# Bias rows seeded into PSUM by ScalarE, with new engine orders, in a graph-attention kernel

## What was changed

- The tenth matmul of each biased product goes. ScalarE copies the bias row into the bank first (a `seed_` stage), and the nine matmuls add to what is there. `value_self` gets its bias that way too, and GpSimd's addition goes. Once at the start, four matmuls of zeros write the four banks.
- The orders of all four engines are new. They reach over pairs: a word with `-` belongs to the pair before. GpSimd gets its own list.
- `val_r` gets its own buffer in place of sharing `proj`'s; `scores` and `probsT` become one buffer for each stream. `junk` moves into `probsT`, and `xT` loads into `work` (for the first pair, `x_in`) in place of a buffer of its own.
- The result is stored by SyncE's queue in place of GpSimd's.

```diff
     "pe": """
-        turn/in/0 context/3/1 project/0/0/0 project/0/0/1 project/0/0/2 value/0/0/0 score/0/0/0
-        turn/in/1 score/0/0/1 value/0/0/1 project/0/1/0 project/0/1/1 context/0/0 project/0/1/2 value/0/1/0
-        score/0/1/0 turn/0/0 score/0/1/1 value/0/1/1 project/1/0/0 project/1/0/1 context/0/1
-        project/1/0/2 value/1/0/0 score/1/0/0 turn/0/1 score/1/0/1 value/1/0/1 project/1/1/0
-        project/1/1/1 context/1/0 project/1/1/2 value/1/1/0 score/1/1/0 score/1/1/1 turn/1/0 value/1/1/1
-        score/2/0 context/1/1 value_right/2/0/0 value_left/2/0/0 value_left/2/0/1 turn_probs/2/0
-        value_right/2/0/1 value_self/2/0/0 context/2/0 turn/1/1 value_self/2/0/1 score/2/1 value_left/2/1/0
-        value_left/2/1/1 value_right/2/1/0 value_self/2/1/1 turn/2/0 value_right/2/1/1 value_self/2/1/0
-        turn_probs/2/1 score/3/0 context/2/1 value_left/3/0/0 value_left/3/0/1 value_right/3/0/0 turn/2/1
-        value_right/3/0/1 value_self/3/0/0 value_self/3/0/1 turn_probs/3/0 score/3/1 context/3/0
-        value_left/3/1/0 value_left/3/1/1 value_right/3/1/1 value_right/3/1/0 value_self/3/1/1 turn_probs/3/1
-        value_self/3/1/0
+        context/2/0- value_self/2/1/1- value_self/2/1/0- value_left/2/1/0- value_right/2/1/0- turn/2/0-
+        score/2/1- value_right/2/1/1- value_left/2/1/1- value_left/3/0/0- turn_probs/2/1- score/3/0-
+        context/2/1- value_self/3/0/0- value_right/3/0/0- value_right/3/0/1- turn/2/1- value_left/3/0/1-
+        value_self/3/0/1- score/3/1- turn_probs/3/0- value_self/3/1/1- context/3/0- value_left/3/1/1-
+        value_right/3/1/1- project/0/0/1 value_left/3/1/0- turn_probs/3/1- project/0/0/2 value_right/3/1/0-
+        project/0/0/0 value_self/3/1/0- score/0/0/0 value/0/0/0 context/3/1- value/0/0/1 score/0/0/1 value/0/1/1
+        project/0/1/1 context/0/0 project/0/1/2 project/0/1/0 turn/0/0 value/0/1/0 score/0/1/0 score/0/1/1
+        project/1/0/0 project/1/0/2 context/0/1 project/1/0/1 value/1/0/1 turn/0/1 score/1/0/0 score/1/0/1
+        value/1/0/0 project/1/1/0 context/1/0 project/1/1/1 project/1/1/2 value/1/1/0 score/1/1/0 score/1/1/1
+        turn/1/0 value/1/1/1 score/2/0 context/1/1 value_right/2/0/0 value_self/2/0/0 value_left/2/0/1
+        value_right/2/0/1 turn_probs/2/0 value_left/2/0/0 value_self/2/0/1 turn/1/1
...
-        bias_pair = sb("bias_pair", [P, D], F32R)
-        self_rows = sb("self_rows", [P, 2, D])
-        pick = sb("pick", [P, NBIAS, P], F32R)
-        pick_f = sb("pick_f", [2 * NBIAS, NBIAS])
-        half_sel = sb("half_sel", [2 * NBIAS, 1])
+        bias_rows = sb("bias_rows", [P, NBIAS, D])
...
-        proj = sb("proj", [P, 2, 6 * S + 8], F32R)
-        scores = sb("scores", [P, ROWS, S])
-        probsT = sb("probsT", [P, 2, 6 * P], F32R)
-
-        bias_f = scores[:, :, :].rearrange("p r j -> p (r j)")[0:2 * NBIAS, 0:D]
-        bias_neg = probsT[0:2 * NBIAS, 0, 0:D]
+        proj = sb("proj", [P, 2, 6 * S], F32R)
+        val_r = sb("val_r", [P, 2, ROWS, VW], F32R)
 
         per = range(STREAMS)
+        scores = [sb(f"scores{s}", [P, ROWS, S]) for s in per]
+        probsT = [sb(f"probsT{s}", [P, 2, 6 * P], F32R) for s in per]
         arena = sb("arena", [P, 2 * STREAMS, ROWS * D])
...
-        xT_in = [sb(f"xT_in{s}", [P, KC * S]) for s in per]
         x_mid = [sb(f"x_mid{s}", [P, ROWS, D]) for s in per]
-        small = [sb(f"small{s}", [P, 64]) for s in per]
-        junk = sb("junk", [P, ROWS, P])
-
-        val_r = proj[:, :, 0:ROWS * VW].rearrange("p h (r v) -> p h r v", r=ROWS)
...
+        def xT_at(s, i):
+
+            return work[s] if i else x_in[s][:, :, :].rearrange("p r d -> p (r d)")
...
             def load_xT(s, i):
-                sp.dma_start(xT_in[s].rearrange("p (k r) -> p k r", k=KC), xT_d[i, s].rearrange("k p r -> p k r"))\
+                if i:
+                    sp.wait_ge(turn_filled, TURN_AT[i - 1, (TURN_PROBS, LAYERS - 1, s, 0)] + 1)
+                sp.dma_start(xT_at(s, i).rearrange("p (k r) -> p k r", k=KC), xT_d[i, s].rearrange("k p r -> p k r"))\
                   .then_inc(xT_loaded[s], 16)
...
+            def store(s, i):
+                sp.wait_ge(y_ready[s], i + 1)
+                sp.dma_start(out_d[i, s].rearrange("r p d -> p r d"), z[s][:, :, :]).then_inc(y_stored[s], 16)
...
             for i in range(1, PAIRS):
-                for s in per:
-                    sp.wait_ge(xT_split[s], i)
-                    load_xT(s, i)
                 for s in per:
                     sp.wait_ge(resid_used[s], i)
                     load_x(s, i)
                 for s in per:
                     sp.wait_ge(adj_used[s], 2 * i)
                     load_adj(s, i)
+                    load_xT(s, i)
+                for s in per:
+                    store(s, i - 1)
+            for s in per:
+                store(s, PAIRS - 1)
+            for s in per:
+                sp.wait_ge(y_stored[s], 16 * PAIRS)
...
-            def values(i, item, w, bias=None):
+            def values(i, item, w):
+
                 _, l, s, r = item
                 featured(i, item)
-                out = bank(i, item)
-                product(out[:, 0:D],
-                        [features(s, k, tile(r)) + weight(w, k, slice(0, D)) for k in range(KC)]
-                        + ([] if bias is None else [(pick[:, bias, :], bias_pair[:, :])])).then_inc(gemm_filled, 1)
+                pe.wait_ge(seeded, SEED_AT[i, item] + 1)
+                out = gemm_ps[GEMM_AT[i, item] % GEMM_BANKS]
+                product(out[:, 0:D], [features(s, k, tile(r)) + weight(w, k, slice(0, D)) for k in range(KC)],
+                        fresh=False).then_inc(gemm_filled, 1)
...
+            pe.wait_ge(bits_set, 1)
+            for b in range(GEMM_BANKS):
+
+                zeros = hT[1][:, 0, :, :].rearrange("p k r -> p (k r)")
+                last = nc.tensor.matmul(gemm_ps[b][:, :], zeros[:, 0:P], zeros[:, 0:BANK], start=True, stop=True)
+            last.then_inc(bits_set, 1)
...
+            def seed(i, item):
+
+                k = GEMM_AT[i, item]
+                if i == 0:
+                    act.wait_ge(bias_loaded, 16 if item[1] == 0 else 32)
+                if k >= GEMM_BANKS:
+                    act.wait_ge(gemm_free[k % GEMM_BANKS], k // GEMM_BANKS)
+                nc.scalar.copy(gemm_ps[k % GEMM_BANKS][:, 0:D], bias_rows[:, SEEDED[item[0]](item[1]), :])\
+                  .then_inc(seeded, 1)
...
-                    dve.wait_ge(self_ready, i * SELF_N + SELF_AT[(SELF, l, s, r)] + 1)
+                    released(dve, i, (SELF, l, s, r))
...
-                    if stage == SELF:
-                        released(pool, now, item)
-                        gp.tensor_tensor(z[s][:, g, :], z[s][:, g, :], self_rows[:, l - 2, :],
-                                         ALU.add).then_inc(self_ready, 1)
-                    if stage == FINISH and l == 3:
-                        pool.wait_ge(y_ready[s], now + 1)
-                        gp.dma_start(out_d[now, s].rearrange("r p d -> p r d"), z[s][:, :, :]).then_inc(y_stored[s], 16)
```

More of the change, by code:

```diff
@@ L66 @@
[L66 to L70, removed]
@@ new lines @@
+        value_right/3/1/0- turn_probs/3/1- project/0/0/0 score/0/0/0 value/0/0/0 turn/in/1 merge/3/1-
+        score/0/0/1 value/0/0/1 attend/0/0 norm/3/1- context/0/0 value/0/1/1 norm/0/0 resid/3/1- stats/3/1-
+        project/0/1/1 project/0/1/2 project/0/1/0 turn/0/0 score/0/1/0 value/0/1/0 score/0/1/1 attend/0/1
+        project/1/0/0 context/0/1 project/1/0/2 norm/0/1 project/1/0/1 score/1/0/0 value/1/0/1 turn/0/1
+        score/1/0/1 value/1/0/0 attend/1/0 project/1/1/0 context/1/0 norm/1/0 project/1/1/1 resid/1/0
@@ new lines @@
+        project/1/1/2 stats/1/0 finish/1/0 value/1/1/0 score/1/1/0 score/1/1/1 turn/1/0 value/1/1/1 attend/1/1
+        score/2/0 context/1/1 norm/1/1 value_right/2/0/0 resid/1/1 mask/2/0 stats/1/1 value_left/2/0/1
+        turn_probs/2/0 finish/1/1 value_left/2/0/0 value_right/2/0/1 turn/1/1 merge/2/0 value_left/2/1/0
+    """,
+    "pool": """
+        attend/1/0- context/1/0- stats/1/0- context/1/1- stats/1/1- attend/1/1- merge/2/0- merge/2/1- merge/3/0-
+        stats/3/0- merge/3/1- context/0/0 stats/3/1- context/0/1
@@ L81, in stage_of, with ahead @@
 def stage_of(word):
-    stage, layer, stream, part = (word.split("/") + ["0"])[:4]
+    stage, layer, stream, part = (word.rstrip("+-").split("/") + ["0"])[:4]
     return stage, -1 if layer == "in" else int(layer), int(stream), int(part)
-TAKES = {engine: [stage_of(word) for word in text.split()] for engine, text in PROGRAMS.items()}
-CARRIED = [(FINISH, LAYERS - 1, 0, 0)] + [(k, LAYERS - 1, 1, 0) for k in (CONTEXT, MERGE, NORM, RESID, STATS, FINISH)]
+def ahead(word):
+    return {"+": 1, "-": -1}.get(word[-1], 0)
+TAKES = {engine: [(ahead(word), stage_of(word)) for word in text.split()] for engine, text in PROGRAMS.items()}
 NW = 12
@@ L91, with written_out, split @@
 AHEAD = 2 * KC
-def first_order(order):
```

(208 more changed lines are left out.)

356 lines of the change are left out of this document (111 added, 245 removed).

## What the kernel has to compute

```python
for l in range(2):                                   # layers 0, 1
    m_left, m_right = h @ W_left[l].T, h @ W_right[l].T
    u = u_left * adj_tri + u_left * diag_mask + u_right * adj_tri.T   # u_x = h m_x^T / sqrt(H)
    delta = exp(u) * adj
    attention = delta / (delta.sum(2) + 1e-10)
    h = relu(layer_norm(attention @ (h @ W_lin[l].T + b_lin[l]), ln_a[l], ln_b[l]))
x = layernorm(x + h)
for l in range(2):                                   # layers 2, 3
    a = softmax(h @ h.T / sqrt(D)) * adj
    attn = a / (a.sum(-1) + 1e-10)
    ctx = (attn * upper) @ (h @ wl.T + bl) + diag(attn) * (h @ ws.T + bs) + (attn * lower) @ (h @ wr.T + br)
    h = relu(layer_norm(ctx) * g + beta)
x = layernorm(x + h)
```

## The kernel as it stood

| | before |
|---|---|
| median of three runs | 2142.45 us |
| profiled execution | 2142.8 us, span 2141.1 us |
| TensorE matmul (PE) busy | 2090.4 us (98%), 13632 matmuls |
| TensorE weight load (PEld) busy | 2057.1 us (96%) |
| VectorE (DVE) busy | 1505.6 us (70%) |
| ScalarE (ACT) busy | 852.4 us (40%) |
| GpSimd (POOL) busy | 379.2 us (18%) |
| load of one graph's xT, issue to landing | 3.2 us (median of 32) |
| chain that ended last | PE 90%, DVE 6%, issue 2%, ACT 1% |

### One profiled run, no edit

How to read it: one execution, slowest core, us unless ns; L and a number is a source line. 1 busy time by engine, 2 the same in 40 slices (tenths; PEclk the granted TensorE clock), 3 DMA queues, 4 the chain that set the end, 5 groups by cost and what they waited for, 6 DMA issues and landing times.

```text
span 2141.1 us, 36493 instructions
## 1 busy us (share of the span) xinstructions
PE 2090.4 (98%) x13632; PEld 2057.1 (96%) x13632; DVE 1505.6 (70%) x4207; ACT 852.4 (40%) x1797; POOL 379.2 (18%) x592
## 2 busy tenths in 40 slices
PE   7999999999999999999999999999999999999997
PEld 7999999999999999999999999999999999999997
DVE  7767677776777767677676776767767676676776
ACT  5443433434433344333433434343343433434333
POOL 0121111211121111121211212111121211212112
PEclk9999999999999999999999999999999999999998
DMA  6110010100101001010100101001010010100000
GB/s 204 42 45 23 23 45 16 53 16 23 45 16 53 16 26 42 16 53 23 31 31 15 60 16 38 23 16 60 16 45 23 23 45 16 45 23 23 30 1 15
DMA packets 57148, 73.54 MB, mean 34 GB/s; under 512 B 3840, under 2 KB 54288, under 8 KB 56976
## 3 DMA queue, kind: packets, MB, share of 16 engines
q1 hardware_dynamic: 53392, 58.63, 8.8%
q0 software_dynamic: 3584, 12.58, 1.6%
HBM read 58.62 MB, written 12.58 MB: 33 GB/s over the span
## 4 chain that ended last, share of the span: by engine, by line
PE 90%; DVE 6%; issue 2%; ACT 1%; DMA 0%; POOL 0%; SPq 0%; DVEq 0%; ACTq 0%
PE gemm_ps L361 69%; PE ctx_ps L361 16%; PE turn_ps L461 3%; PE turn_ps L447 2%; DVE small L776 1%; DVE proj L681 1%; DVE arena L827 1%; DVE arena L813 1%; DVE val L681 1%; DVE arena L838 1%; DVE small L780 0%; DVE x_mid L801 0%; DVE scores L725 0%; DMA x_mid<-w_dram 0%; DVE scores L732 0%
## 5 line engine op out<-in xcount | busy, mean ns | idle before, releaser
L361 PE MATMUL gemm_ps<-w_hi,hT 128*128 128x384 f32 x3072 | 874.3, 339 | 0.1
L361 PEld LDWEIGHTS gemm_ps<-w_hi,hT 128*128 128x128 f32 x3072 | 563.0, 188 | 0.3 <-DVE w_lo L672 0.3
L361 PE MATMUL gemm_ps<-w_lo,hT 128*128 128x384 f32 x1536 | 516.4, 336 | 0.0
L361 PE MATMUL gemm_ps<-hT,w_hi 128*128 128x256 f32 x2304 | 415.4, 282 | 11.7 <-DVE hT L690 11.6
L361 PEld LDWEIGHTS gemm_ps<-hT,w_hi 128*128 128x128 f32 x2304 | 361.0, 189 | 12.3 <-issue 10.5
L548 ACT CAST proj<-gemm_ps 128x512 fp32r<-128x512 f32 (+1 forms) x320 | 175.1, 547 | 422.3 <-PE gemm_ps L361 422.3
L996 POOL TENSOR_TENSOR small<-small,exps 128x2 f32<-128x2 f32 x192 | 150.7, 785 | 1057.9 <-DVE small L795 456.4
L361 PE MATMUL gemm_ps<-hT,w_lo 128*128 128x256 f32 x1152 | 324.4, 282 | 0.0
L361 PEld LDWEIGHTS gemm_ps<-w_lo,hT 128*128 128x128 f32 x1536 | 288.9, 188 | 0.0
L361 PE MATMUL ctx_ps<-val,probsT 128*128 128x386 f32 x1344 | 280.8, 340 | 1.3 <-issue 0.7
L681 DVE TENSOR_TENSOR proj<-gemm_ps,proj 128x512 fp32r<-128x512 f32 (+1 forms) x320 | 201.0, 632 | 76.3 <-ACT proj L548 76.3
(11 more groups left out here) (97 smaller groups left out, 2542.4 us busy)
## 6 DMA issues: line engine op xcount, KB each, us to landing
xT_in<-xT_dram SPq DMA_DIRECT2D x32, 384.0 KB, 3.2
x_in<-x_dram SPq DMA_DIRECT2D x32, 384.0 KB, 3.1
out_dram<-arena POOLq DMA_DIRECT2D x32, 384.0 KB, 2.9
adj<-adj_dram SPq DMA_DIRECT2D x32, 256.0 KB, 2.7
adjT<-adjT_dram SPq DMA_DIRECT2D x32, 256.0 KB, 3.1
sym<-adjT_dram SPq DMA_DIRECT2D x32, 256.0 KB, 3.7
x_mid<-w_dram SPq DMA_DIRECT2D x28, 192.0 KB, 2.4
arena<-w_dram SPq DMA_DIRECT2D x8, 192.0 KB, 3.7
```

Of the source, the lines that this page charges most:

```text
L361: ins = nc.tensor.matmul(out, st, mv, start=(done == 0), stop=(done == len(first + last) - 1))
```

## Timing with the edit

Run time went down by 2.7%.

The kernel after the change takes 2085.53 us (median of four runs, 2084.92 to 2086.19) beside 2142.54 us for the kernel before on the same chip: a ratio of 0.9734, 95% interval 0.9717 to 0.9751. It is 57 us faster; 80 were forecast, and the time lies above the range.

What follows compares the result with a forecast made beforehand. The prediction took TensorE to bound the kernel from end to end: 2142 us less 66 for the removed matmuls gave 2076, less 14 for the new orders gave 2062 us, range 2046 to 2082.

Steps and rivals of the forecast that it cites:

- TensorE bounds the kernel from end to end, and only two of its waits recur: TensorE, whole kernel: busy 98% of the span; once a pair it waits for x_mid (12.1 us in all) and proj (10.5).
- The tenth matmul costs 0.173 us, not its record of 0.34: Biased products on TensorE: by the distance of starts, each removed matmul is worth 0.173 us, its record overlapping its neighbours.
- 24 x 16 x 0.173 = 66 us, all of it on the path: TensorE, 24 biased products in each of 16 pairs: removing the tenth matmuls takes the time from 2142 to 2076 us.
- ScalarE's copies are 0.48 us each and cause few stalls: ScalarE: 32 bias copies a pair, 246 us in all, leave it near 55% busy; three other banks' products, 4.7 us, cover them.
- The rival, that each copy costs TensorE 0.24 us: In-order ScalarE: 512 copies each cost TensorE half their length, making 2076 about 2199 us; chance of slower 0.04.
- The load of xT into a work buffer that comes free late is covered: Load of xT: its 3.2 us are covered by three products and a context stage, some 7 us.
- The new orders give back 14 us: TensorE's two recurring waits: one more projection before turn/1/0 and projections interleaved before the first scores save 14 of 22.6 us.
- the wait for x_mid: TensorE before turn/1/0: one more projection, about 2 us, stands against a wait of 0.8 us, 12.1 us in all.
- Head and tail keep their length: Start and end of the kernel: their length stays unchanged, so no time is added or taken off there.

## Looking back

### Why the prediction was right about the direction and 24 us too low

A stage is written `stage/layer/stream/part`, and a *biased product* is one of the 24 of a pair whose tenth matmul added the bias row. Distances between stages are means over pairs 2 to 13.

**Main cause.** TensorE lost 384 matmuls of 0.173 us, 66 us of work, but only about 45 us came out: with the copies left out, the new kernel took 2087.5 us without the tenth matmuls and 2132.7 us with them; in the kernel before the same removal brought 41.3 us. Most of the other 21 to 25 us turned into waits of TensorE for other engines: in the new orders 1.15 of the 4.15 us of work taken from a pair came back as waiting, 18 us in all (some 3 us more fall in the first and last pair and are not traced). The largest part, 0.69 us a pair, is lost between `context/1/1` and `context/2/0`. Behind the matmuls of `context/1/1`, VectorE has a fixed row of work, in the order of its list, before TensorE can transpose the next probabilities. Its timeline in the kernel after:

```profile
981.68 0.57 DVE L806 BATCH_NORM_STATS2 small<-ctx_ps 128x6 f32<-128x384 f32 x1 [0.42 <-PE ctx_ps L381]
...
982.81 1.14 DVE L843 SCALAR_TENSOR_TENSOR arena<-ctx_ps,small,ln_rows 128x384 f32<-128x384 f32 x2
...
984.35 1.15 DVE L857 SCALAR_TENSOR_TENSOR arena<-arena,small,ln_rows 128x384 f32<-128x384 f32 x2
985.41 0.55 DVE L711 TENSOR_TENSOR val_r<-gemm_ps,val_r 128x384 fp32r<-128x384 f32 x1
985.88 1.02 DVE L868 SCALAR_TENSOR_TENSOR arena<-arena,x_in 128x384 f32<-128x384 f32 x2
...
987.91 0.41 DVE L793 TENSOR_TENSOR arena<-scores,adj 128x256 f32<-128x256 f32 x1
```

VectorE starts when `context/1/1` ends, at 981.68, and works almost without a pause until the mask is done at 988.32; the transposes start at 988.38. What TensorE has to do in between, four products, sets only how long it then stands. That is why the distance from the last matmul of `context/1/1` to the first transpose is 7.08 us with and without the tenth matmul, and why, in the kernel after with its copies, four extra matmuls per pair between `context/1/1` and `context/2/0` left the time at 2085.2 us and a pair at 127.85 us, while four in the products of layer 3 raised them to 2096.4 and 128.54 us. Four biased products stand between `context/1/1` and `context/2/0`, and 4 x 0.173 = 0.69 us of the removed 4.15 are lost there.

The rest goes the same way at two other places where TensorE transposes what other engines make of a context stage. From `context/1/0` to the first product behind `turn/1/0` it is 10.10 us with and without the tenth matmul of the one biased product in between, which loses 0.17 us. From `context/2/1` to the first product behind `turn/2/1`, where VectorE, GpSimd and ScalarE finish the rows in turn, it is 5.86 us with the tenth matmuls of two biased products and 5.84 without, which loses 0.32 us. These are readings of the traces; no run changed one of these two places alone. In the old orders the same three places take 0.69, 0.17 and 0.26 us of the 1.49 lost a pair; the rest is spread over waits of less than 0.1 us each.

The steps, one by one:

- *TensorE bounds the kernel from end to end, and only two of its waits recur.* The first half came from the 98% of busy time, and it is the error behind the main cause. A matmul's record is 0.34 us long where the next can start after 0.17, so the rows of waits hide up to 0.17 us of each wait. In the kernel before, the gap before `turn_probs/2/0` was already 0.37 us in place of 0.17. The weight loads, whose records end sooner, showed it; the prediction did not go by that row (group of the kernel before: count, busy us, mean ns, idle before, releaser):

```profile
L447 PEld LDWEIGHTS turn_ps<-ident,arena 128*128 128x128 f32 x384 | 44.5, 140 | 7.3 <-DVE arena L763 5.8
```

- *The tenth matmul costs 0.173 us, not its record of 0.34.* Right: 64 of them in products without a wait behind them cost 10.9 us, 0.17 each.
- *24 x 16 x 0.173 = 66 us, all of it on the path.* This step failed, by 21 of the 24 us. The matmuls were worth 45.2 us in the new orders and 41.3 in the old; the rest stood ahead of waits that start from something before the removed work.
- *ScalarE's copies are 0.48 us each and cause few stalls.* Right: 0.49 us, and the distance from pair to pair is 127.84 us with them and 127.87 without. The rival, that each copy costs TensorE 0.24 us, is out by this.
- *The load of xT into a work buffer that comes free late is covered.* Right: no recurring wait of TensorE is for it; ScalarE waited for it 14 times, 1.0 us at most.
- *The new orders give back 14 us.* The size was near, for partly other reasons: orders, own buffers and SyncE's stores together won 9.7 us with the tenth matmul in place and 13.6 us without it. In the steady state they won more, 131.92 - 130.87 = 1.05 us a pair with the tenth matmul, 17 us in all; the wait for x_mid went as forecast (before `turn/1/0` it is 0.35 us from the matmul ahead to the first transpose, where it was 1.09). In return they made two stretches longer. Before `context/1/0` that distance is 0.43 us in place of 0.12, the ordinary distance there. And VectorE's new list puts the low half of a value product and a residual, 1.41 us, ahead of the mask, so the 7.08 us behind `context/1/1` were 5.68 in the old orders. The rest was given back in the first and last pair. Which of orders, buffers and stores did it wasn't taken apart.
- *Head and tail keep their length.* Wrong by some 8 us. From the start to the first `context/1/1` it was 81.2 us and is 84.2, and from the last `context/1/1` to the end 81.2 and 82.1, though 8 and 16 matmuls (1.4 and 2.8 us) are gone there. In the first pair the seven bias rows, spread over all partitions, held up a weight chunk, ScalarE and with them TensorE; loading six of them later brought 3.7 us, while leaving out the copies left a wait of 2.8 us there. In the last pair the new order has no projections of a next pair to put between the last products (a reading of the list; no run tried another end); TensorE stands 2.9 us there, as the timeline of after shows (waits in brackets), where the kernel before had no wait:

```profile
2061.21 0.41 PE L381 MATMUL gemm_ps<-w_hi,hT 128*128 128x384 f32 x1 [0.39 <-ACT gemm_ps L582]
...
2064.07 0.42 PE L381 MATMUL gemm_ps<-w_hi,hT 128*128 128x384 f32 x1 [1.04 <-ACT gemm_ps L582]
...
2067.37 0.60 PE L381 MATMUL ctx_ps<-val_r,probsT 128*128 128x386 f32 x2 [1.49 <-issue]
```

The sum of what was measured: 2142.4 - 9.7 (orders, buffers, stores) - 45.2 (matmuls) - 2.0 (with the copies; in the traces this is mostly the 3.4 us at 1.2 GHz in the last pair that only the kernel without copies has) = 2085.5 us.

Against the forecast, then: 21 us too much for the removed matmuls, 4 too much for the orders, and 2 the other way, a side effect of how the last pair's wait is split that no step of the prediction had.

The Trainium skill says under "Perfetto Trace Analysis", section "Optimization Strategies", that where TensorE idles for other engines, the engines that block the critical path are what to optimize. By that rule the next gain here is VectorE's row of work behind `context/1/1`, and the traces agree: cutting TensorE's work there brought nothing. No run here shortened VectorE's row or moved the mask ahead in it.

### What to carry to other kernels

Before counting a removed instruction in full, find the next wait behind it on its engine: if what that wait is for starts from something ahead of the removed work, the gain ends there, however busy the engine looks. Look for such waits, the short ones too, by the distance of starts or by the weight loads, since overlapping matmul records hide up to half a record. In a software pipeline over pairs, look at the first and the last pair separately: a load or a filler that the steady state hides isn't hidden there.

### What the runs showed of the hardware

- Copies by ScalarE into PSUM ahead of accumulating matmuls cost TensorE nothing measurable: 512 copies, 127.84 against 127.87 us from pair to pair.
- A wait of 3.3 us on TensorE in the first pair of the kernel after was followed by 3.4 us at 1.2 GHz, and without the copies one of 3.4 us in the last pair likewise. This is not so each time: in the kernel with four matmuls more ahead of the waits, a wait of 3.2 us at the same place of the first pair left the clock at 2.4 GHz, and in the new kernel with tenth matmuls and no copies one of 2.9 us in the first pair was followed by 6.8 us at 1.2 GHz and one of 2.85 us in the last pair by none while TensorE worked. The waits of up to 1.0 us that come in every pair of the kernel before left the clock at 2.4 GHz.
- The 192 KB weight chunk took 8.31 us to land behind 1344 KB of bias rows and 5.48 us behind 192 KB of them. All of these loads are issued by SyncE. The Trainium skill ("DMA: Bandwidth & Descriptors", section "Issuing engines are not separate DMA queues") says that DMAs of all issuing engines run on the same 16 DMA engines and interleave there. By that rule another issuing engine would not have helped; no run here tried it.
- The projections' matmuls, 128x256, start 119 ns apart in the kernel after (median over a product's inner matmuls), also where the copies are left out, and 117 in the kernel before. The removal of the tenth matmul in the old kernel leaves 117, so it goes with the orders, the buffers or the accumulation over both halves of a bank; which one stays open. It is at most 216 x 2 ns = 0.4 us a pair.
